# Normalisation, projection and restacking of two narrow attentions as one stage, with the restacked rows sent through memory

## The edit

For layers 0 and 2, `normalise`, the setup block of layer 0 and `project_small` become one block, `open_small`. K's projection no longer stands behind the normalisation in program order; q is projected group by group as zT comes. Restacking goes through two tensors in memory: each part of q (in each of four groups of columns) and of k is stored with one transfer, and each of the three row offsets is fetched with one transfer for all four subsets, after both stores have landed. That makes 25 transfers for each attention instead of 60. The fills that VectorE did at the start of `attend_small` are done by GpSimd in `open_small`, with tiles that now outlive the block. In layer 0 the context, wk and bk are loaded ahead of the other inputs. `attend_small` is otherwise as before.

```diff
-    def __init__(self, m):
+    def __init__(self, m, q_dram, k_dram):
...
+        self.v2 = m.sb("v2", [P, B, D])
+        self.kbd = [m.sb(f"kbd{i}", [P, SUBSETS, HG, KEYS], F32R) for i in range(3)]
+        self.vaug = [m.sb(f"vaug{i}", [P, 2, 4 * (NA + 2 * HD)]) for i in range(2)]
+        self.mxs = [m.sb(f"mxs{i}", [P, TPB, P], F32R) for i in range(2)]
+        self.zeros = m.sb("zeros", [P, TPB, P])
+        self.k_stored, self.k_there = m.sem("k_stored"), m.sem("k_there")
+        self.q_stored = [m.sem(f"q_stored{g}") for g in range(GROUPS)]
+    def store(self, sp, dram, part, src, cols, stored):
+        sp.dma_start(dram[part][:, cols], src[:, cols].bitcast(F32)).then_inc(stored, 16)
+    def fetch(self, sp, dram, out, cols, stored, there):
+        sp.wait_ge(stored, 32)
+        for row, part in ((0, 0), (32, 0 if out is self.q else 1), (64, 1 if out is self.q else 0)):
+            src = dram[part].rearrange("(s r) c -> r s c", r=32)[:, :, cols]
+            sp.dma_start(out[row:row + 32, :, cols].bitcast(F32), src).then_inc(there, 16)
+    def spread(self, nc, b, groupmask):
+        return nc.gpsimd.tensor_tensor(
+            self.kbd[b % 3][0:ROWS, :, :, :],
+            self.k[:, :, b * KEYS:(b + 1) * KEYS].unsqueeze(2).broadcast_to([ROWS, SUBSETS, HG, KEYS]),
+            groupmask.unsqueeze(1).unsqueeze(3).broadcast_to([ROWS, SUBSETS, HG, KEYS]), ALU.mult)
+def open_small(nc, tag, x, ident, root, zT, w, st, ctx2T, groupmask, takes, loads=None, arrived=None, ident_loaded=None,
+               first=None):
...
         def _(sp):
-            def restack(out, src, cols, row, there):
-                for s in range(SUBSETS):
-                    sp.dma_start(out[row:row + 32, s, cols].bitcast(F32), src[32 * s:32 * s + 32, cols].bitcast(F32))\
-                        .then_inc(there, 16)
-            every = slice(0, B * KEYS)
+            if loads is not None:
+                loads(sp)
             sp.wait_ge(k_high_ready, 1)
-            restack(st.k, st.k_high, every, 0, st.k_there)
-            restack(st.k, st.k_high, every, 64, st.k_there)
+            st.store(sp, st.k_dram, 0, st.k_high, every, st.k_stored)
             sp.wait_ge(k_low_ready, 1)
-            restack(st.k, st.k_low, every, 32, st.k_there)
-            for g in range(GROUPS):
-                cols = slice(g * 512, (g + 1) * 512)
-                sp.wait_ge(q_high_ready, g + 1)
-                restack(st.q, st.q_high, cols, 0, st.q_there[g])
-                restack(st.q, st.q_high, cols, 32, st.q_there[g])
-                sp.wait_ge(q_low_ready, g + 1)
-                restack(st.q, st.q_low, cols, 64, st.q_there[g])
...
+            st.store(sp, st.k_dram, 1, st.k_low, every, st.k_stored)
+            st.fetch(sp, st.k_dram, st.k, every, st.k_stored, st.k_there)
+            for g in range(GROUPS + 1):
+                if g < GROUPS:
+                    sp.wait_ge(q_high_ready, g + 1)
+                    st.store(sp, st.q_dram, 0, st.q_high, cols(g), st.q_stored[g])
+                    sp.wait_ge(q_low_ready, g + 1)
+                    st.store(sp, st.q_dram, 1, st.q_low, cols(g), st.q_stored[g])
+                if g > 0:
+                    st.fetch(sp, st.q_dram, st.q, cols(g - 1), st.q_stored[g - 1], st.q_there[g - 1])
+        @block.gpsimd
+        def _(pool):
+            nc.gpsimd.memset(st.zeros[:, :, :], 0.0)
+            for i in range(2):
+                nc.gpsimd.memset(st.vaug[i][:, :, :], 0.0)
+            pool.drain()
+            for i in range(2):
+                nc.gpsimd.tensor_copy(st.mxs[i][:, :, :], st.zeros[:, :, :])
+            if first is not None:
+                pool.wait_ge(*first["loaded"])
+            for i in range(2):
+                for half in range(2):
+                    rows = slice(64 * half, 64 * half + 64)
+                    for pair in range(4):
+                        c = pair * NA + 8 * HD + 2 * pair + half
+                        pool.drain()
+                        nc.gpsimd.memset(st.vaug[i][rows, :, c:c + 1], 1.0)
+            for i in range(3):
+                pool.drain()
+                nc.gpsimd.tensor_copy(st.kbd[i][ROWS:P, :, :, :].rearrange("p s h k -> p (s h) k"),
+                                      takes[ROWS:P, :].unsqueeze(2).broadcast_to([P - ROWS, HEADS, KEYS]))
+            pool.drain()
...
+            def low_q(g):
+                dve.wait_ge(q_high_ready, g + 1)
+                nc.vector.scalar_tensor_tensor(out=st.q_low[:, cols(g)], in0=pq[g % 3][:, :], scalar=w["bq"][:, 0:1],
+                                               in1=st.q_high[:, cols(g)], op0=ALU.add, op1=ALU.subtract)\
+                    .then_inc(q_low_ready, 1)
...
             dve.wait_ge(k_high_ready, 1)
             nc.vector.scalar_tensor_tensor(out=st.k_low[:, :], in0=pk[:, :], scalar=w["bk"][:, 0:1], in1=st.k_high[:, :],
                                            op0=ALU.add, op1=ALU.subtract).then_inc(k_low_ready, 1)
             for g in range(GROUPS):
+                if g % 2 == 0:
+                    half = g // 2
+                    h = slice(half * HALF, (half + 1) * HALF)
+                    dve.wait_ge(std_ready, half + 1)
+                    nc.vector.reciprocal(rstd[:, h], std[:, h])
+                    dve.drain()
+                if g >= 2:
+                    dve.wait_ge(turned, g - 1)
+                for j in range(GROUP):
+                    t = g * GROUP + j
+                    last = nc.vector.tensor_scalar(zn[g % 2][:, j, :], x[:, t, :], mean[:, t:t + 1], rstd[:, t:t + 1],
+                                                   ALU.subtract, ALU.mult)
+                last.then_inc(normed, 1)
+                if g == 2 and first is None:
+                    low_q(0)
+            if first is not None:
+                dve.wait_ge(*first["loaded"])
+                for i in range(2):
+                    last = nc.vector.tensor_scalar(first["hides"][:, :, i, :], first["mask"], -1.0e9 * HD ** 0.5, None,
+                                                   ALU.mult)
+                last.then_inc(hidden, 1)
+                low_q(0)
+            for g in range(1, GROUPS):
+                low_q(g)
+            if first is not None:
+                first["prepare"](dve)
+                hidesT = first["hidesT"]
+                dve.wait_ge(hides_high, 1)
+                nc.vector.tensor_tensor(hidesT[KEYS:P, :], pk[KEYS:P, 0:PAIR], hidesT[KEYS:P, :], ALU.subtract)\
+                    .then_inc(hides_low, 1)
             dve.wait_ge(v_done, 1)
-            nc.vector.tensor_tensor(v2_all[:, :, :], pv[:, :].rearrange("p (b d) -> p b d", d=D),
...
+            def root_of(half):
+                h = slice(half * HALF, (half + 1) * HALF)
+                act.wait_ge(var_ready, half + 1)
+                nc.scalar.activation(std[:, h], var[:, h], ACT.Sqrt, scale=root[0], bias=root[1]).then_inc(std_ready, 1)
+            def high_k():
+                act.wait_ge(k_done, 1)
+                nc.scalar.activation(st.k_high[:, :], pk[:, :], ACT.Identity, bias=w["bk"][:, 0:1]).then_inc(k_high_ready, 1)
+            def high_q(g):
+                act.wait_ge(q_done, g + 1)
+                nc.scalar.activation(st.q_high[:, cols(g)], pq[g % 3][:, :], ACT.Identity, bias=w["bq"][:, 0:1])\
+                    .then_inc(q_high_ready, 1)
+            nc.scalar.activation(scratch[:, :], root[1], ACT.Sqrt)
+            if first is None:
+                high_k()
+                root_of(0)
+            else:
+                root_of(0)
+                act.wait_ge(ctx_turned, 1)
+                turned_ctx = pv[:, 0:B * KEYS].rearrange("p (b k) -> p b k", k=KEYS)
+                nc.scalar.activation(ctx2T[:, :, :, :], turned_ctx.unsqueeze(2).broadcast_to([P, B, 2, KEYS]), ACT.Copy)\
+                    .then_inc(ctx_out, 1)
+                nc.scalar.activation(first["ctxT"][:, :].rearrange("p (b k) -> p b k", k=KEYS), turned_ctx, ACT.Copy)\
+                    .then_inc(ctx_out, 1)
+                high_k()
+            root_of(1)
+            for g in range(GROUPS):
+                act.wait_ge(turned, g + 1)
+                nc.scalar.activation(zT[:, cols(g)], ps_t[g % 2][:, :], ACT.Copy).then_inc(evacuated, 1)
+                if g >= 2:
+                    high_q(g - 2)
+            for g in range(GROUPS - 2, GROUPS):
+                high_q(g)
+            if first is not None:
+                act.wait_ge(hides_turned, 1)
+                nc.scalar.activation(first["hidesT"][:, :], pk[:, 0:PAIR], ACT.Copy).then_inc(hides_high, 1)
+            act.drain()
+            nc.scalar.activation(scratch[:, :], root[1], ACT.Exp)
+        @block.tensor
+        def _(pe):
+            def project_k():
+                nc.tensor.matmul(pk[:, :].rearrange("p (b k) -> p b k", k=KEYS), w["wk"][:, :], ctx2T[:, :, 0, :],
+                                 start=True, stop=True).then_inc(k_done, 1)
+            def project_v():
+                for b in range(B):
```

(189 more changed lines are left out.)

26 lines of the change are left out of this document (8 added, 18 removed).

## The program it belongs to

```
x = x + _L0_xattn_ref(_layernorm(x, axis=-1), ctx_1024, ctx_1024, mask_1x1xSxS2_fk1, L0_xattn_wq, ...)
x = x + _L0_ffn_ref(...)
x = x + _L1_xattn_ref(...)
x = x + _L1_ffn_ref(...)
x = x + _L2_xattn_ref(_layernorm(x, axis=-1), ctx_1024, L2_xattn_Wq, L2_xattn_bq, L2_xattn_Wk, ...)
x = x + _L2_ffn_ref(...)
x = x + _L3_xattn_ref(...)
x = x + _L3_ffn_ref(...)

# each of the two attentions, per head of 8 elements:
q, k, v = z @ wq + bq, ctx @ wk + bk, ctx @ wv + bv      # z = layernorm(x)
out = softmax(q @ k.T / sqrt(8)  [masked in layer 0]) @ v
return concat_heads(out) @ wo + bo
```

## The kernel as it stood

| what | before |
|---|---|
| runs | 1666.53, 1655.84, 1669.77 us |
| profiled execution's own time | 1663.92 us |
| its span in the trace | 1662.1 us |
| mean granted clock of TensorE | 0.841 of full speed |
| busy: TensorE matmul | 1282.1 us (77%) |
| busy: VectorE | 995.0 us (60%) |
| busy: ScalarE | 722.9 us (43%) |
| busy: GpSimd | 614.7 us (37%) |

### Its profile

One profiled execution on the slowest core, in us unless ns is written; L12 is line 12 of the kernel. 1 busy time (PEld: TensorE's weight loads), 2 busy tenths in 40 slices (PEclk: granted clock), 3 DMA queues, 4 the chain that ended last, 5 costly groups with the idle time before them and its releaser, 6 DMA issues. The chain is left out here.

```text
span 1662.1 us, 24143 instructions
## 1 busy us (share of the span) xinstructions
PE 1282.1 (77%) x7118; PEld 1055.1 (63%) x7118; DVE 995.0 (60%) x2089; ACT 722.9 (43%) x1277; POOL 614.7 (37%) x566
## 2 busy tenths in 40 slices
PE   3297569998897899704994269699966549999997
PEld 2296348987654599703883159578854437787876
DVE  4255668887425377552665143568767776677775
ACT  2043446666332555322562123355542225555554
POOL 0231454432000133164331031149945306666765
PEclk9598869999798899856997555789985659999998
DMA  4530011110000000231112300022212106444433
GB/s 96 170 54 1 1 34 38 38 38 5 1 1 0 20 1 0 76 102 44 47 47 56 79 16 1 20 78 83 82 58 79 40 4 141 116 125 117 127 117 103
DMA packets 75841, 93.63 MB, mean 56 GB/s; under 512 B 16346, under 2 KB 42333, under 8 KB 75754
## 3 DMA queue, kind: packets, MB, share of 16 engines
q1 hardware_dynamic: 73154, 87.85, 18.9%
q0 software_dynamic: 2272, 4.24, 0.8%
q10 hardware_dynamic: 336, 0.59, 0.1%
HBM read 70.01 MB, written 8.92 MB: 47 GB/s over the span
## 5 line engine op out<-in xcount | busy, mean ns | idle before, releaser
L2485 POOL TENSOR_TENSOR e_h<-e_h,e_gate 128x512 f32<-128x512 f32 x128 | 188.1, 1487 | 144.6 <-DVE e_h L2537 87.3
L2542 DVE TENSOR_TENSOR e_h_low<-e_h,e_h_high 128x512 fp32r<-128x512 f32 x132 | 117.7, 891 | 77.7 <-ACT e_h_high L2472 77.5
L2472 ACT ACTIVATE e_h_high<-e_h 128x512 fp32r<-128x512 f32 x132 | 83.5, 633 | 103.6 <-POOL e_h L2485 95.8
L407 POOL TENSOR_TENSOR t_kbd<-a_k,groupmask 96x1024 fp32r<-96x1024 f32 x16 | 31.2, 1950 | 213.5 <-PE t_ps_t L453 80.9
L228 PE MATMUL n_ps_t<-ident,n_zn 128*128 128x128 f32 x128 | 34.4, 433 | 89.9 <-DVE n_zn L167 82.0
L1130 PE MATMUL u_ps_o<-u_vaug,u_pT 128*128 128x72 f32 x768 | 96.9, 269 | 0.0
L2537 DVE TENSOR_TENSOR e_h<-e_s,e_ps_b 128x512 f32<-128x512 f32 x132 | 89.2, 677 | 10.4 <-ACT e_s L2457 5.8
L1130 PEld LDWEIGHTS u_ps_o<-u_vaug,u_pT 128*128 128x128 f32 x768 | 93.4, 192 | 0.0
L2457 ACT ACTIVATE e_s<-e_ps_a 128x512 f32<-128x512 f32 x132 | 77.6, 588 | 25.4 <-PE e_ps_a L1493 22.8
L1061 POOL TENSOR_TENSOR u_kbd<-u_keys,groupmask 96x512 fp32r<-96x512 f32 x60 | 62.9, 1069 | 62.1 <-DMA u_keys<-s_k 36.8
L228 PEld LDWEIGHTS n_ps_t<-ident,n_zn 128*128 128x128 f32 x128 | 23.9, 224 | 97.6 <-DVE n_zn L167 77.5
(11 more groups left out here) (455 smaller groups left out, 3983.5 us busy)
## 6 DMA issues: line engine op xcount, KB each, us to landing
e_gate<-gates_by_expert SPq DMA_DIRECT2D x256, 128.0 KB, 3.1
e_gate<-gates_by_expert SPq DMA_DIRECT2D x32, 256.0 KB, 3.3
w_raw<-in_L1w SPq DMA_DIRECT2D x24, 256.0 KB, 4.2
a_q<-a_q_high SPq DMA_DIRECT2D x64, 64.0 KB, 2.0
u_qs<-s_q SPq DMA_DIRECT2D x16, 192.0 KB, 2.6
u_keys<-s_k SPq DMA_DIRECT2D x8, 384.0 KB, 3.5
w_w<-in_L2w SPq DMA_DIRECT2D x24, 128.0 KB, 2.7
sorted<-blank SPq DMA_DIRECT2D x1, 2535.0 KB, 17.2
```

The lines of the kernel that those rows point to most:

```text
L2472: nc.scalar.activation(h_parts[k % 3][0][:, :], h[k % 3][:, :], ACT.Copy).then_inc(high_ready, 1)
L2485: nc.gpsimd.tensor_tensor(h[c % 3][:, :], h[c % 3][:, :], gate[pair % SLOTS][:, :], ALU.mult)\
L2542: nc.vector.tensor_tensor(h_parts[k % 3][1][:, :], h[k % 3][:, :], h_parts[k % 3][0][:, :], ALU.subtract).then_inc(low_ready, 1)
```

## A guess before measuring

SyncE's queue was taken as the limit, issuing 60 transfers at 0.64 us each while TensorE idled; savings of 35 us in the second attention and 37 us in the first, 72 us in all, gave 1594 us, range 1578 to 1610 us.

## Timing with the edit

Run time went down by 2.8%.

| | before | after |
|---|---|---|
| median | 1661.18 us (4 runs) | 1615.89 us (4 runs) |
| lowest to highest | 1652.35 to 1669.77 us | 1605.30 to 1620.53 us |
| ratio | | 0.9719, 95% interval 0.964 to 0.9798 |
| span of the profiled execution | 1662.1 us | 1603.5 us |

What follows compares the result with a forecast made beforehand.

Steps and rivals of the forecast that it cites:

- the 35 us of the sum: Second attention's opening: 22 + 3 + 3 + 5 + 5 - 3 us, the forecast saving there.
- 7 of 12 k transfers fewer: SyncE's restacking of k: its part of the 35 fewer transfers, together worth 22 us of issue at 0.64 us each.
- the other five hidden: SyncE's queue in the opening: k's five remaining transfers go out beside the normalisation, another 3 us.
- one join: Second attention: the join of the first two blocks goes, saving TensorE about 2.9 us.
- q projected beside the normalisation: Opening: projecting q, and issuing its transfers, while normalisation runs was estimated to save 5 us.
- 28 fewer at 0.64 us: SyncE's restacking of q: its part of the 35 fewer transfers, together worth 22 us of issue.
- one landing and the wait for it: Last group's trip through memory: a landing of about 2.6 us and its wait, set against the gain as 3 us.
- fills moved to GpSimd: Last issue to first score, 7.5 and 7.7 us: moving VectorE's fills leaves 1.88 plus about 0.8 us, saving some 5 us.
- The score loops: The loops after each opening: expected unchanged by the change.
- The forecast way to the other side: Each store and fetch awaits the previous landing: 25 trips of 3.3 us, kernel about 1750 us; given little weight.

Runs made afterwards that it cites:

- a second session: The changed kernel measured once more, unchanged, beside the kernel before: median 1608.23 us against 1658.9 us; ratio 0.9645, formed without its longest run.

## Review

### Why the forecast had the direction and missed the size

The main cause of the gain is shown: SyncE's restacking transfers held both openings, the stretches from an attention's first statistics to its first score, and they now end earlier. In the profiled pair the openings fell from 67.6 and 61.9 us to 37.4 and 36.5 us, 55.7 us of the 58.6 us by which the span shrank. About half is due to each part of the change: with the stages merged but the 60 direct transfers kept, the openings were 28.5 us shorter than before; with the 25 transfers through memory put into the old stages, 30.9 us shorter. The first figure holds GpSimd's fills too: 5.0 of the 13.7 us that this kernel saved in the second opening came behind the last transfer.

The forecast, 1594 us, took the right limit: back-to-back issue at 0.64 us a transfer with nothing beside it. The DMA engines' share of 0.42 in that stretch agrees. It missed the size: 72 us were forecast, 45.3 us measured in the medians (1661.18 to 1615.89 us), 50.7 us in a second session. For the second attention the 35 us of the sum compare like this, the terms gathered by the place where they act:

| part of the opening | forecast | measured |
|---|---|---|
| ahead of the first q transfer: 7 of 12 k transfers fewer (4.5), the other five hidden (3), one join (2.9), q projected beside the normalisation (5) | 15.4 us | 8.6 us |
| q's transfers: 28 fewer at 0.64 us (17.9), less one landing and the wait for it (3) | 14.9 us | 11.6 us |
| behind the last issue: fills moved to GpSimd | 5 us | 5.2 us |

In the first attention, with one more join of 2.9 us in the sum, 18.3, 14.9 and 5 us were forecast (rounded there to 37 us in all) and 11.0, 14.3 and 4.9 us measured. So in both openings most of the shortfall, 6.8 and 7.3 us, lies ahead of the first q transfer.

- The step that failed first was "projecting q beside the normalisation, and issuing its transfers there, I estimate at 5 us", for which the sum had no row. It gave next to nothing: q's last low part was ready 21.8 us after the statistics began before the change and 21.1 us after it, although a join of 2.9 us had gone. In the changed kernel VectorE waited 3.67 us for the first high part before it normalised the last rows; with only that order turned round, q was ready 1.8 us earlier and the first score came 1.6 us earlier.
- Of the k transfers and the join the sum was also too large. Part of k's issue had already run beside q's projection: q's first high part was there 18.0 us after the statistics, and its first transfer left at 23.9 us, so only 5.9 us could be won, where 7.5 us had been set down. After the change the first high part was there after 15.3 us: 2.7 us earlier, for join and overlap together, where 7.9 us had been set down. No run parts the two.
- The second step that failed was the trip through memory, "a landing of about 2.6 us and the wait for it", counted once. SyncE issues in order, so each group's fetches stand behind two stores' landing, and behind them stand the stores of the next group. It waited for q's stores twice, 5.6 us in all. With the fetches of the second attention reading rows that were already in memory, the opening fell from 36.5 to 31.7 us.
- The 2.6 us came from a row of another stage, read as if a landing had one length. In the second opening q's first four stores, of 256 KB, landed in 2.0 to 2.2 us, and the last four, issued among the fetches, in 5.6 to 7.3 us; from the first fetch to the last the DMA engines' share was 0.98, and 1.05 behind the last store. With q's transfers at half the bytes these last four took 3.3 to 4.0 us, and the opening 32.2 us. The Trainium skill (Perfetto Trace Analysis, DMA Instruction — HWDGE) says that a transfer's semaphore is raised only once its write is confirmed, and that this can take surprisingly long, above all when the target is memory. The trace shows no sign of the target here: ahead of the fetches the stores to memory landed in 2.0 us, as did the direct 64 KB transfers, which stay on the chip. So size and target do not make the late stores late; what differs is the fetches under way with them.
- Issue itself was cheaper than forecast: 0.48 us for a transfer with its gap, 9.6 us for 20, against 12.8 us in the sum. The 18.7 us that q's transfers took are these 9.6 us, 5.6 us of landing and 3.5 us of waiting for parts of q, against 15.8 us in the sum (12.8 and 3): the cheap issue hid about half of the two waits' excess.
- The score loops were expected unchanged; those of the second attention took 89.7 us in place of 94.1 us, as the granted clock rose 57 us after the first score in place of 69 us (shown below).
- The openings explain 53 to 56 us; the medians show 45 and 51 us. The same kernel ranged from 1597.32 us at a mean granted clock of 0.865 to 1622.22 us at 0.848, and the intervals hold both, so this rest of the miss stays open.

The forecast way to the other side, every transfer waiting for the one ahead, did not come: only the fetches wait.

What neither the forecast nor the change touched: the score loop begins only when SyncE's program of the opening has ended. In the second attention all data of the first score had landed by 906.0 us, and the first score came at 915.63 us. An estimate from these two times is that a start on the data's arrival would be worth up to 9.6 us there; no run tested it.

### What to carry to other kernels

When a queue's issue is the limit and transfers are made fewer and larger, ask what the next limit is: here the bytes went up (each q row is stored once and fetched as before), the DMA engines went from a share of 0.42 to one of 1.05, and the stores' landing, for which the fetches wait, from 2.0 us to 5.6 to 7.3 us. In an in-order queue, a wait for a landing also delays everything behind it, so count it once for each place where the queue meets it, not once for the kernel. A row of merged transfers can hold such a wait, so read the waits beside it before calling the issue slow. And work moved beside an earlier stage gains only if the last piece is ready earlier: follow the last piece through every engine's program order before giving the overlap a price.

### What was not expected of the hardware

In the second attention TensorE's granted clock stays at 0.50 of full speed, its 1.2 GHz level, long after the scores begin, although TensorE has work nearly all the time. Stretches of the changed kernel, whose first score came at 915.63 us (start and end, length, busy time and count of TensorE's matmuls, its weight loads, VectorE, ScalarE and GpSimd, then granted clock, share of the DMA engines, GB/s):

```profile
917.00:967.00 50.00, 44.96 (x196) 42.44 (x196) 23.11 (x49) 16.36 (x34) 15.27 (x18) 0.50 0.01 3
970.00:1000.00 30.00, 27.20 (x213) 25.35 (x212) 14.63 (x42) 15.93 (x36) 2.71 (x3) 0.95 0.00 1
```

of the kernel before (first score at 968.59 us):

```profile
970.00:1037.00 67.00, 62.94 (x278) 59.89 (x278) 27.66 (x65) 23.31 (x48) 14.69 (x18) 0.50 0.00 1
1038.00:1061.00 23.00, 19.88 (x160) 18.12 (x158) 9.14 (x29) 10.19 (x24) 0.00 (x0) 1.00 0.00 1
```

and of the kernel with the merged stage and direct transfers (first score at 952.66 us):

```profile
955.00:980.00 25.00, 20.61 (x90) 19.24 (x90) 13.37 (x23) 8.58 (x16) 9.12 (x12) 0.50 0.00 1
985.00:1025.00 40.00, 36.31 (x298) 34.06 (x298) 21.34 (x60) 21.97 (x48) 8.14 (x9) 1.00 0.01 2
```

The same score code began at the low level each time, after an idle TensorE. In the changed kernel the mean of 0.95 over the last 30 us leaves 3 us at 0.50, so the clock rose to 2.4 GHz at about 973 us, 57 us after the first score; in the other kernel it rose between 980 and 985 us, 27 to 32 us after it; in the kernel before between 1037 and 1038 us, 69 us after it. The stretch from the first score to the next stage took 89.7, 79.5 and 94.1 us. So a change to an opening can go with another clock, and another time, of the loop behind it, here by some 10 us. Such a gain need not last: in the same trace of the kernel with direct transfers, the stages between the first attention's scores and the next layer's statistics took 269.5 us (137.8 to 407.3 us) at a mean granted clock of 0.86, against 259.0 us (122.4 to 381.4 us) at 0.90 in the changed kernel.

In the low stretch of the changed kernel TensorE was busy for 44.96 of 50 us; what made the clock rise when it did was not settled here.
